# State mask and own term moved to ScalarE and GpSimd, the gate projected one batch later, two output stores

**Profile.** One profiled execution on the slowest core, in us unless ns is written; L12 is line 12 of the kernel. 1 busy time (PEld: TensorE's weight loads), 2 busy tenths in 40 slices (PEclk: granted clock), 3 DMA queues, 4 the chain that ended last, 5 costly groups with the idle time before them and its releaser, 6 DMA issues.

```text
span 123.7 us, 2370 instructions; the slowest of 8 cores (122.1 to 123.7 us)
## 1 busy us (share of the span) xinstructions
PE 115.4 (93%) x860; PEld 105.3 (85%) x860; DVE 85.7 (69%) x180; ACT 66.1 (53%) x124; POOL 45.0 (36%) x54
## 2 busy tenths in 40 slices
PE   5989899999999999999998996998899999999991
PEld 5869799998899999999997985675598888898990
DVE  0668899869876696649979799999377752340341
ACT  4556873497645764866945799930055323223320
POOL 4010000563326414443998268959000043033200
PEclk9999999999999999999999999999999999999999
DMA  3999997664797427894000000000000000000001
GB/s 89 185 272 267 302 354 199 180 175 156 188 257 201 139 76 217 209 315 192 5 0 0 0 3 0 5 0 3 0 0 0 5 0 0 0 0 0 5 0 42
DMA packets 4187, 12.50 MB, mean 101 GB/s; under 512 B 592, under 2 KB 1232, under 8 KB 4048
## 3 DMA queue, kind: packets, MB, share of 16 engines
q1 hardware_dynamic: 3888, 12.19, 34.1%
q10 hardware_dynamic: 288, 0.16, 0.5%
HBM read 12.22 MB, written 0.13 MB: 100 GB/s over the span
## 4 chain that ended last, share of the span: by engine, by line
PE 63%; DVE 12%; DMA 8%; issue 5%; POOL 5%; ACT 3%; SPq 1%; POOLq 0%; DVEq 0%
DMA raw<-in_w 8%; PE Y L1154 7%; PE Y L1156 6%; PE Y L1155 6%; PE G L1219 5%; PE U L1219 5%; POOL sil L433 3%; PE U L1154 3%; PE U L1272 3%; PE G L1154 3%; PE G L1156 3%; PE U L1156 3%; PE U L1155 3%; PE G L1155 3%; PE G L1223 2%
## 5 line engine op out<-in xcount | busy, mean ns | idle before, releaser
L433 POOL TENSOR_TENSOR sil<-sil,cb 128x512 f32<-128x512 f32 (+1 forms) x11 | 16.5, 1505 | 35.5 <-ACT sil L565 20.3
L790 DVE TENSOR_TENSOR w_lo<-raw,w_hi 128x1024 fp32r<-128x1024 f32 (+2 forms) x21 | 22.9, 1103 | 1.1 <-ACT w_hi L557 1.0
L1154 PE MATMUL Y<-w_hi,turned_sb 128*128 128x256 f32 x75 | 21.6, 288 | 0.4 <-DVE turned_sb L842 0.2
L557 ACT CAST w_hi<-raw 128x1024 fp32r<-128x1024 f32 (+2 forms) x20 | 19.1, 972 | 3.7 <-DMA raw<-in_w 3.7
L1155 PE MATMUL Y<-w_hi,turned_sb 128*128 128x256 f32 x75 | 20.9, 278 | 0.0
L1156 PE MATMUL Y<-w_lo,turned_sb 128*128 128x256 f32 x75 | 20.9, 278 | 0.0
L583 ACT CAST turned_sb<-T 128x512 fp32r<-128x512 f32 (+2 forms) x21 | 11.2, 540 | 10.0 <-PE T L1235 8.3
L811 DVE TENSOR_TENSOR T<-sil,U 128x512 f32<-128x512 f32 (+1 forms) x14 | 8.8, 637 | 9.3 <-POOL sil L433 9.3
L1154 PEld LDWEIGHTS Y<-w_hi,turned_sb 128*128 128x128 f32 x75 | 14.1, 188 | 1.1 <-DVE turned_sb L842 0.7
L433 POOL TENSOR_TENSOR sil<-sil,comb 128x512 f32<-128x512 f32 (+1 forms) x5 | 5.4, 1078 | 25.6 <-ACT sil L568 25.6
L1154 PE MATMUL U<-h_hi,w_hi 128*128 128x256 f32 x50 | 14.2, 284 | 0.4 <-DVE w_lo L790 0.4
(11 more groups left out here) (203 smaller groups left out, 269.6 us busy)
## 6 DMA issues: line engine op xcount, KB each, us to landing
raw<-in_w SPq DMA_DIRECT2D x15, 512.0 KB, 5.8
aw<-in_aw SPq DMA_DIRECT2D x1, 1280.0 KB, 10.4
raw<-in_w SPq DMA_DIRECT2D x3, 384.0 KB, 6.8
raw<-in_w SPq DMA_DIRECT2D x3, 256.0 KB, 3.7
cst<-in_consts SPq DMA_DIRECT2D x1, 514.5 KB, 6.8
x<-in_x ACTq DMA_DIRECT2D x1, 128.0 KB, 3.1
x<-in_x SPq DMA_DIRECT2D x1, 128.0 KB, 2.9
power_t<-in_decay_rows SPq DMA_DIRECT2D x1, 128.0 KB, 7.1
```

Source lines behind the costliest of these rows:

```text
L433: nc.gpsimd.tensor_tensor(by, by, weight, ALU.mult).then_inc(scaled_done, 1)
L557: nc.scalar.copy(piece(w_hi, i), raw[:, i % RAW, 0:n]).then_inc(hi_done, 1)
L790: nc.vector.tensor_tensor(piece(w_lo, i), raw[:, i % RAW, 0:n], piece(w_hi, i).bitcast(F32), ALU.subtract).then_inc(lo_done, 1)
L1154: nc.tensor.matmul(out, m_h, w_h, start=first, stop=False)
```

**Starting point.**

| what | us |
|---|---|
| median of 3 runs (lowest, highest) | 125.44 (125.29, 125.74) |
| profiled execution | 125.61, span of its slowest core 123.7 |
| VectorE, first outer product of batch 0 to the end of the gating | 70.41 to 87.74 |
| GpSimd, first multiplication by r to the end of the last | 72.50 to 86.32 |
| TensorE, identity products that add the own term (L1346) | from 81.93, 0.61 |
| TensorE, `keep_clock` after batch 5 (L1272) | from 82.38, 0.83 |
| busy over the span: PE, DVE, ACT, POOL | 93%, 69%, 53%, 36% |

**Reference program.**

```python
def step(S, inp):
    r_t, k_t, v_t = inp
    kv = k_t[..., :, None] * v_t[..., None, :]
    o = jnp.einsum('bhi,bhij->bhj', r_t, S + u[None, :, :, None] * kv)
    S = w[None, :, :, None] * S + kv
    return (S, o)
...
y = o * sigmoid(xg @ Wg.T) @ Wo.T
return layernorm(y) * ln_w + ln_b
```

**Change tried.** VectorE no longer masks the prefix state nor multiplies the own term by the values: ScalarE copies each out of PSUM, and GpSimd multiplies in SBUF, behind its batches 3 and 4. The mean for the second output matrix is scaled on ScalarE. ScalarE copies the keys ahead of the values. The gate's projection stands behind the spreading of batch 4 and no longer ahead of it. The last addition is made in two halves of the columns, each with its own store, one issued by SyncE and one by ScalarE.

```diff
--- before.py
+++ after.py
@@ -333,11 +333,12 @@
         v_out, k_out, r_out, g_out, kpre_out, vpre_out = (
             sem(f"{n}_out") for n in ("v", "k", "r", "g", "kpre", "vpre"))
         spread_done, v_hi_done, v_lo_done = (sem(n) for n in ("spread_done", "v_hi_done", "v_lo_done"))
-        rs_last = sem("rs_last")
+        rs_last, right_stored = sem("rs_last"), sem("right_stored")
         vb_done, kv_done, scan_done, rs_done, sum_done = (
             sem(n) for n in ("vb_done", "kv_done", "scan_done", "rs_done", "sum_done"))
-        state_mm, sm_done, ruk_done, rw_done, diag_mm, own_done = (
-            sem(n) for n in ("state_mm", "sm_done", "ruk_done", "rw_done", "diag_mm", "own_done"))
+        state_mm, sm_out, sm_done, ruk_done, rw_done, diag_mm, own_out, own_done = (
+            sem(n) for n in ("state_mm", "sm_out", "sm_done", "ruk_done", "rw_done", "diag_mm", "own_out",
+                             "own_done"))
         gate_done, og_done, wo_mm, wz_mm, z_step, att_added = (
             sem(n) for n in ("gate_done", "og_done", "wo_mm", "wz_mm", "z_step", "att_added"))
         prep_stat, prep_mean, wo_mean, x_mean, wz_made, wz_mean, wo_mid, wz_mid, x_mid_done = (
@@ -392,8 +393,9 @@
             sp.dma_start(aw[:], aw_d).then_inc(aw_loaded, 16)
 
             sp.wait_ge(ffn_added, 3)
-            sp.dma_start(out_d, out_sb).then_inc(out_stored, 16)
+            sp.dma_start(out_d[:, 0:P], out_sb[:, 0:P]).then_inc(out_stored, 16)
             sp.wait_ge(out_stored, 16)
+            sp.wait_ge(right_stored, 16)
 
         @block.gpsimd
         def _(pool):
@@ -495,6 +497,16 @@
 
                     pool.wait_ge(powers_done, K + 1)
                     nc.gpsimd.tensor_tensor(rw[:], r_t[:], power_c[:], ALU.mult).then_inc(rw_done, 1)
+                if b == 3:
+
+                    pool.wait_ge(sm_out, 1)
+                    nc.gpsimd.tensor_tensor(sm, sm, state_mask.unsqueeze(1).broadcast_to([P, K, P]),
+                                            ALU.mult).then_inc(sm_done, 1)
+                if b == 4:
+
+                    pool.wait_ge(own_out, 1)
+                    pool.wait_ge(v_out, 1)
+                    nc.gpsimd.tensor_tensor(own, own, v_t, ALU.mult).then_inc(own_done, 1)
 
             for s in range(STEPS_1, STEPS):
                 if routed(s):
@@ -681,10 +693,10 @@
             act.wait_ge(pads_set, 3)
             act.wait_ge(v_mm, 1)
             nc.scalar.copy(v_hi[:, :, 1:P + 1], by_k(half(U[0], 0))).then_inc(v_hi_done, 1)
+            act.wait_ge(k_mm, 1)
+            nc.scalar.copy(ks[:, :, 1:P + 1], by_k(half(U[1], 0))).then_inc(k_out, 1)
             act.wait_ge(v_lo_done, 1)
             nc.scalar.copy(v_t, by_k(half(U[0], 0))).then_inc(v_out, 1)
-            act.wait_ge(k_mm, 1)
-            nc.scalar.copy(ks[:, :, 1:P + 1], by_k(half(U[1], 0))).then_inc(k_out, 1)
             scale_prefix("v")
             act.wait_ge(r_mm, 1)
             nc.scalar.copy(r_t[:], by_k(half(T[1], 0))).then_inc(r_out, 1)
@@ -708,10 +720,16 @@
             act.wait_ge(g_out, 1)
             nc.scalar.activation(g_t[:], g_t[:], ACT.Copy, scale=0.5, bias=0.5).then_inc(gate_done, 1)
 
+            act.wait_ge(state_mm, 1)
+            nc.scalar.copy(sm, by_k(half(T[1], 0))).then_inc(sm_out, 1)
+            act.wait_ge(diag_mm, 1)
+            nc.scalar.copy(own, by_k(half(Y[1], 0))).then_inc(own_out, 1)
+
             act.wait_ge(wo_mean, 1)
             act.wait_ge(wz_made, K)
             for k in range(K):
                 nc.scalar.activation(wo[:, k, :], wo[:, k, :], ACT.Identity, bias=neg_wo[:, k:k + 1]).then_inc(wo_mid, 1)
+            nc.scalar.activation(neg_wz[:], wz_total[:], ACT.Copy, scale=-1.0 / C).then_inc(wz_mean, 1)
             act.wait_ge(wz_mean, 1)
             for k in range(K):
                 nc.scalar.activation(wz[:, k, :], wz[:, k, :], ACT.Identity, bias=neg_wz[:, k:k + 1]).then_inc(wz_mid, 1)
@@ -733,6 +751,10 @@
                 if s > STEPS_1:
                     it_high(s - 1)
             it_high(STEPS - 1)
+
+            act.wait_ge(ffn_added, 4)
+            act.dma_start(out_d[:, P:], out_sb[:, P:]).then_inc(right_stored, 16)
+            act.wait_ge(right_stored, 16)
 
         @block.vector
         def _(dve):
@@ -955,11 +977,6 @@
                 nc.vector.scalar_tensor_tensor(out=wz[:, k, :], in0=wo[:, k, :], scalar=prep_mv[:, 1 + k, 0:1],
                                                in1=ln_w, op0=ALU.subtract, op1=ALU.mult,
                                                accum_out=wz_total[:, k:k + 1]).then_inc(wz_made, 1)
-
-            def output_mean():
-
-                dve.wait_ge(wz_made, K)
-                nc.vector.tensor_scalar(neg_wz[:], wz_total[:], -1.0 / C, None, ALU.mult).then_inc(wz_mean, 1)
 
             for t in (OWN, PRE):
                 dve.wait_ge(x_loaded[t], 16)
@@ -1073,16 +1090,6 @@
                 dve.wait_ge(powers_done, 1)
                 nc.vector.tensor_tensor(k_pre, half(U[0], 0), power_t[:], ALU.mult).then_inc(kpre_out, 1)
 
-            def mask_state():
-                dve.wait_ge(state_mm, 1)
-                nc.vector.tensor_tensor(sm[:], by_k(half(T[1], 0)), state_mask.unsqueeze(1).broadcast_to([P, K, P]),
-                                        ALU.mult).then_inc(sm_done, 1)
-
-            def own_values():
-                dve.wait_ge(diag_mm, 1)
-                dve.wait_ge(v_out, 1)
-                nc.vector.tensor_tensor(own, by_k(half(Y[1], 0)), v_t, ALU.mult).then_inc(own_done, 1)
-
             def last_times_r(u):
 
                 b = BATCHES - 1
@@ -1091,7 +1098,7 @@
                 nc.vector.tensor_tensor(by_unit(rs(b))[:, u], by_unit(state[:, b % 2])[:, u], r_t[:],
                                         ALU.mult).then_inc(rs_last, 1)
 
-            between = {1: (prefix_keys,), 3: (mask_state,), 4: (own_values,)}
+            between = {1: (prefix_keys,)}
             dve.wait_ge(pads_set, 3)
 
             v_low()
@@ -1100,7 +1107,6 @@
             dve.wait_ge(k_out, 1)
             outer(0)
             scan(0, 0, UB)
-            output_mean()
             outer(1)
             for b in range(1, SPLIT_AT):
                 outer(b + 1)
@@ -1146,7 +1152,11 @@
                 product(s)
                 it_low(s - 1)
             it_low(STEPS - 1)
-            add_ffn(OWN, STEPS - 1, out_sb)
+            dve.wait_ge(down_done, STEPS)
+            for k in range(K):
+                cols = slice(k * P, (k + 1) * P)
+                nc.vector.scalar_tensor_tensor(out=out_sb[:, cols], in0=half(Y[OWN], 0)[:, cols], scalar=0.5,
+                                               in1=x[:, OWN, cols], op0=ALU.mult, op1=ALU.add).then_inc(ffn_added, 1)
 
         @block.tensor
         def _(pe):
@@ -1418,6 +1428,10 @@
             for b in range(BATCHES):
                 if b + 2 < BATCHES:
                     spread_v(b + 2)
+                if b == 2:
+                    pe.wait_ge(xm_g_done, 1)
+                    pe.wait_ge(ffn_added, 2)
+                    own_project("g", Y[1], g_mm)
                 if b == 0:
                     pe.wait_ge(xm_pre_done, 2)
                     pe.wait_ge(k_out, 1)
@@ -1430,10 +1444,6 @@
                     sum_heads(b // 2 - 1)
                 if b >= 5:
                     keep_clock(U[1], ident, WARM_SUMS)
-                if b == 1:
-                    pe.wait_ge(xm_g_done, 1)
-                    pe.wait_ge(ffn_added, 2)
-                    own_project("g", Y[1], g_mm)
                 if b == 2:
                     prefix_state()
             sum_heads(GROUPS_OF_SUMS - 1)
```

**Effect.** The kernel needs nearly the same time, 0.42% less.

The change made the kernel faster by 0.4%: 124.95 us median against 125.47 us (22 runs each), ratio 0.9958 with a 95% interval of 0.9947 to 0.9968. One of the 22 runs of the changed kernel took 137.40 us, with one die at a granted clock of 0.82 to 0.83, and the ratio leaves it out. The profiled execution took 125.19 us, its slowest core (now core 7) 123.5 us; the granted clock is 1.0 there, 0.998 or more on the others.

The account below looks back on a forecast made before the run. VectorE was taken to set the pace up to the gating, but little of its 1.0 us to reach the end: attention 0.1 us later to 0.1 earlier, stores saving 0.1 to 0.2, giving 125.3 us, range 124.7 to 125.9.

Parts of the forecast that it names:

- the 0.3% that it named as the bound: Whole kernel's time: within 0.3% of before given chance 0.44, faster 0.36, slower 0.20.
- VectorE would run 1.0 us ahead: VectorE before the gating: two operations of 0.40 us removed, earlier keys, mean and batch 4's spreading put it about 1.0 us ahead.
- The earlier keys: Keys copied ahead of the values: about 0.2 us of VectorE's lead of about 1.0 us.
- The later gate: Spreading of batch 4 no longer waits behind the gate: part of VectorE's 1.0 us, no size of its own.
- GpSimd would take most of it back: GpSimd's idle 0.66 and 0.76 us before batches 4 and 5 filled by moved multiplications; batch 5 ends at 84.1, against 84.23.
- the way from the own term to the gating: TensorE waits for own term until 82.8 us; products and sums end near 85.05, against 84.91; then 1.53 and 0.85 us.
- a fixed 0.85 us: Last sums on TensorE, at the attention's end: the same 0.85 us as before, behind 1.53 us.
- The stores: Kernel's end: each of two stores moves half the bytes, estimated to save 0.1 to 0.2 us on the whole.
- the 0.1 us more of the forecast: Last addition in two halves: together some 0.1 us longer than the whole's 0.42 us.

**Why the prediction was right in its range and too careful in its middle.**

The forecast was 125.3 us (124.7 to 125.9), most likely without a measurable difference; measured were 124.95 us and a ratio of 0.9958 (0.9947 to 0.9968), beyond the 0.3% that it named as the bound.

The main cause of the gain is the attention, which is 0.37 us shorter (24.37 us from the addition to x to the gating before, 24.00 after, by the median of the cores). GpSimd used to wait 0.66 and 0.76 us for VectorE's scans; now it has the mask and the own term to do in that time, does not wait, and ends its last multiplication by r 0.36 us earlier, and with it ends the attention. With the two moves alone the attention took 24.01 us and the kernel 124.97 us, ratio 0.9962. The moves are enough, but not the only way: with the new order alone (keys' copy first, later gate, mean on ScalarE) the mask and the own term stayed on VectorE, and still the attention took 24.08 us and the kernel 125.09 us, ratio 0.9972 (0.9960 to 0.9985). A second part, some 0.2 us, lies outside the span of the cores and does not come from what the change computes.

Times of the changed kernel below are those of its core 7 less 0.15 us, by which that core came later to the addition to x than core 3 of the kernel before.

- **That VectorE would run 1.0 us ahead was right:** 0.96 us at its last outer product. One of the terms behind it was wrong. The earlier keys were to give 0.2 us; they gave 0.08 us at the first outer product and nothing at the third, which starts at 72.94 us where it had started at 72.95, since it has to wait for TensorE's spreading of its values (ended at 72.90 us). The later gate gave more than its wait of 0.17 us: 0.26 us at the outer product of batch 4.
- **That GpSimd would take most of it back was right, but not how much.** The forecast put the mask, batch 4, the own term and batch 5 into its idle times and let batch 5 end at 84.1 us, 0.1 us earlier than before; it ended at 83.89, 0.34 us earlier. The forecast added whole lengths, 1.28 and 0.65 us. In the trace each of these instructions starts about 0.05 us before the one ahead of it has ended: from the start of one to the start of the next it is 1.23 and 0.60 us. GpSimd's batches 1 to 3 did not move by a hundredth, as forecast. So of VectorE's 0.96 us, 0.37 came through, and VectorE's last scans now wait 0.32 us for GpSimd.
- **The step that failed is the way from the own term to the gating, a sum over TensorE.** It had two faults. First, the forecast added busy lengths behind the own term: 0.61 for the identity products, about 0.8 for the clock products, 0.85 for the sums, 2.26 us in all, from 82.8 us, and so came to 85.05 us, 0.14 us later than before. Groups of matmuls overlap (the clock products start 0.16 us before the identity products have ended), so such lengths count the overlaps twice. In the chain the three take 0.71 + 0.67 + 0.57, or 1.95 us, from 82.73 us, and these sums end at 84.68 us, 0.23 us sooner than the 84.91 they had. Second, it took the last sums behind them as a fixed 0.85 us. A part of that was a wait: their last products need VectorE's last multiplication, which ended at 86.60 us before and at 86.24 us after, and in both kernels the gating begins 0.71 or 0.72 us behind it. TensorE had 0.29 us to spare there before and 0.15 us after, so its chain did not decide. VectorE's last multiplication in turn ended 0.28 us after GpSimd's last one in both kernels (86.32 and 85.96 us). With some 0.36 us in place of a loss of 0.1 to a gain of 0.1 the attention alone makes the kernel measurably faster.
- **Work passed from VectorE to GpSimd.** The Trainium skill, "Perfetto Trace Analysis", section "Optimizing Scalar/DVE Operations", warns that this may not help, as the two share an SBUF read port. Here it helped, as GpSimd had idle time: VectorE's scans of 512 columns (1.21 us) and GpSimd's multiplications by r (1.28 us) are as long as before, and the moved ones take 0.65 us. One instruction shows what may be such a cost. VectorE's last multiplication, of two SBUF operands, took 0.94 us in place of 0.78; it now starts 0.66 us before GpSimd's last one ends, where it was 0.50 us, and both times it ends 0.28 us after it, as if it had been held until GpSimd was done. No run was made to isolate this.
- **The stores were forecast to save 0.1 to 0.2 us; in the changed kernel no saving can be seen.** With its single store it took 124.89 us (ratio 0.9961), with two 124.95 (0.9958). The two halves of the addition took 0.49 us for 0.42, near the 0.1 us more of the forecast. From the last addition to the end of the span it is 2.57 us with one and 2.66 with two, which is no more than three unused semaphores did (2.67 for 2.59 us). In the kernel before, the two stores alone gave a ratio of 0.9986 (0.9971 to 1.0), all of it outside the span (1.81 us for 1.99). Half the bytes land hardly sooner: 1.6 us from issue against 1.7 us for the whole. For transfers issued by GpSimd the Trainium skill, "DMA: Bandwidth & Descriptors", section "Anatomy of one DMA — SWDGE (gpsimd) path", puts most of a fixed cost of about 2 us on the confirmation that the last byte has landed. These stores are issued by SyncE and ScalarE; their 1.6 and 1.7 us for 64 and 128 KB also are a cost that is nearly all fixed, but no run here shows where it lies.
- **What the forecast had no term for:** device time outside the span of the slowest core, 1.99 us before and 1.70 us after. With the moves alone it was 1.77 us, with the stores alone 1.81, with the whole change and one store 1.79; all of these give ScalarE at least two instructions more. With the new order alone, which gives it one more, it was 1.96 us. Four one-column copies in an idle stretch of ScalarE, added to the kernel before, lowered it from 2.04 to 1.84 us; four instructions on GpSimd did not (2.07 us), nor did three unused semaphores (1.99 us). So instructions that compute nothing of use, added to ScalarE's program, are enough to lower it. Whether their number or their place in memory matters, how either acts on the time outside the span, and whether the effect lies ahead of the first instruction or behind the last is open.

**What to carry to other kernels.**

When work leaves the engine that sets the pace, lay out the next engine's schedule with its idle brackets, from start to start: here GpSimd's batch 5 came 0.34 us earlier and the attention was 0.37 us shorter. Two remedies for the same wait do not add: the moves were worth 0.36 us alone and the new order 0.29 us, both together 0.37. Chains are to be summed from starts, never from busy lengths, over TensorE (1.95 us for a sum of 2.26) and over GpSimd as well. An engine that is never idle can still wait inside a group of instructions: ask what the last of them needs, which here was VectorE's last multiplication and not TensorE's own chain. A difference of 0.2 us in a kernel of this size can stand between two programs with the same instructions, so look for a stage that became shorter, and at the time outside the span, before a change is given the credit.

**What the runs showed of the hardware that was not expected.**

- Device time less the span of the slowest core is not a constant: 2.0 us for the kernel before on three chips (medians of 1.99, 2.01 and 2.04), 1.84 us with four idle copies more on ScalarE, 1.62 us with the whole change on the semaphores of before.
- The end of the span and what lies outside it are best read together, from the last addition on. The sum is 4.58 us for the kernel before, 4.54 with the new order alone, and 4.66 both with the unused semaphores and with four instructions more on GpSimd. It is 4.36 with the moves alone, 4.34 with the stores alone, 4.36 with the change and one store, 4.36 with the whole change, 4.31 with that on the semaphores of before and 4.39 with four copies more on ScalarE. The gains of moves and stores at this place do not add either.
- A multiplication of 256 columns took VectorE 0.40 us with one operand in PSUM and GpSimd 0.65 us in SBUF, after a copy by ScalarE of 0.36 or 0.37 us. Neither the scans of 512 columns (1.21 us) nor GpSimd's multiplications by r (1.28 us) became longer when both engines worked side by side without a gap. Only VectorE's last multiplication did, from 0.78 to 0.94 us, and in all ten kernels it ended 0.27 to 0.30 us after GpSimd's last one.
